# Mode products of a Fourier layer: images innermost, four weight buffers, weights loaded into both halves of the partitions

**Trace summary.** One profiled execution on the slowest core, in us unless ns is written; L12 is line 12 of the kernel. 1 busy time (PEld: TensorE's weight loads), 2 busy tenths in 40 slices (PEclk: granted clock), 3 DMA queues, 4 the chain that ended last, 5 costly groups with the idle time before them and its releaser, 6 DMA issues.

```text
span 7804.4 us, 327025 instructions
## 1 busy us (share of the span) xinstructions
PE 6405.6 (82%) x142381; PEld 4104.4 (53%) x142381; DVE 4871.4 (62%) x6972; ACT 4294.0 (55%) x4353; POOL 488.9 (6%) x271
## 2 busy tenths in 40 slices
PE   6799968888888788788888688888887999976766
PEld 4677733386666433586666333866664333334444
DVE  3377789914777799517777899147775222235555
ACT  2366655514777555216776555147776888853323
POOL 3300000041000000230000000410000000000000
PEclk8899999989999899999999999899999999988888
DMA  6677789898999899889999898989996333320000
GB/s 184 187 274 272 276 287 314 290 322 303 378 381 385 310 313 313 293 305 362 376 377 379 285 312 286 329 314 378 377 384 259 145 140 140 142 79 4 4 4 4
DMA packets 473101, 2042.36 MB, mean 262 GB/s; under 512 B 63568, under 2 KB 261072, under 8 KB 378832
## 3 DMA queue, kind: packets, MB, share of 16 engines
q1 hardware_dynamic: 472912, 2039.60, 72.3%
HBM read 1261.45 MB, written 775.95 MB: 261 GB/s over the span
## 4 chain that ended last, share of the span: by engine, by line
issue 65%; PE 19%; POOL 5%; DMA 5%; ACT 4%; DVE 2%; ACTq 0%; SPq 0%; POOLq 0%; DVEq 0%
PE ps L859 5%; DMA arena<-field 4%; POOL arena L650 3%; POOL arena L649 2%; PE ps L781 2%; PE ps L868 2%; ACT arena L1272 2%; ACT arena L1366 2%; PE ps L788 1%; DVE arena L1741 1%; PE ps L875 1%; PE ps L805 1%; ACT arena L1345 0%; PE ps L757 0%; PE ps L1122 0%
## 5 line engine op out<-in xcount | busy, mean ns | idle before, releaser
L1272 ACT ACTIVATE arena<-arena,norm 128x1024 f32<-128x1024 f32 x1024 | 1225.2, 1234 | 458.8 <-DMA arena<-field 458.2
L1345 ACT ACTIVATE arena<-ps,small 128x1024 f32<-128x1024 f32 x1024 | 1081.4, 1106 | 586.2 <-PE ps L788 530.0
L1681 DVE BATCH_NORM_STATS2 stats_ax<-arena 128x512 f32 (+1 forms) x2048 | 1263.4, 682 | 210.9 <-ACT arena L1345 210.8
L1279 ACT ACTIVATE arena<-arena,norm 128x1024 f32<-128x1024 f32 x784 | 909.5, 1232 | 703.5 <-DMA arena<-field 680.6
L788 PEld LDWEIGHTS ps<-cst,arena 32*64 32x64 f32 x65536 | 799.4, 134 | 453.5 <-issue 390.0
L781 PE MATMUL ps<-arena,pw 64*64 64x512 f32 x6144 | 817.4, 640 | 250.2 <-ACT arena L1345 244.0
L1614 DVE STREAM_TRANSPOSE arena<-arena 128x1024 f32<-128x1024 f32 x784 | 907.0, 1229 | 29.4 <-ACT arena L1279 29.4
L788 PE MATMUL ps<-cst,arena 32*64 32x64 f32 x65536 | 849.0, 236 | 44.4 <-issue 44.4
L673 PE MATMUL ps<-arena,cst 64*32 64x512 f32 x6272 | 598.6, 593 | 312.7 <-DVE arena L1628 312.7
L689 PE MATMUL ps<-arena,cst 32*32 32x256 f32 x25088 | 753.3, 380 | 39.7 <-issue 21.8
L757 PE MATMUL ps<-arena 128*128 128x128 f32 x3072 | 678.3, 389 | 127.9 <-POOL arena L650 65.1
(11 more groups left out here) (324 smaller groups left out, 6278.8 us busy)
## 6 DMA issues: line engine op xcount, KB each, us to landing
arena<-field SPq DMA_DIRECT2D x448, 2048.0 KB, 9.3
field<-arena SPq DMA_DIRECT2D x256, 2048.0 KB, 12.4
products<-arena SPq DMA_DIRECT2D x128, 1024.0 KB, 5.9
arena<-products SPq DMA_DIRECT2D x256, 512.0 KB, 12.7
spectra<-arena SPq DMA_DIRECT2D x192, 512.0 KB, 4.0
arena<-spectra SPq DMA_DIRECT2D x24, 4096.0 KB, 16.4
arena<-in_wr SPq DMA_DIRECT2D x64, 512.0 KB, 7.1
arena<-in_wi SPq DMA_DIRECT2D x64, 512.0 KB, 8.7
```

What stands on the lines that cost most here:

```text
L1272: act.activation(v, v, func, bias=norm[:, 1:2], scale=norm[:, 0:1]).then_inc(s_h.sem, 1)
L1279: act.activation(a_x[buf][:, cols], a_y[buf][:, cols], func, bias=norm[:, 1:2], scale=norm[:, 0:1]).then_inc(a_h.sem, 1)
L1345: act.activation(c_o[1 - buf][:, o:o + 2 * BANK], ps[:, bank:bank + 2, :].rearrange("p a b -> p (a b)"), ACT.Identity, bias=layer_bias).th ...
L1681: dve.bn_stats(stats[:, (p - 1) * 8 + n, :], c_o[1 - buf][:, n * BANK:(n + 1) * BANK]).then_inc(c_bn.sem, 1)
```

**Starting point.**

| | before |
|---|---|
| time, median of 3 runs | 7788.44 us (7787.14 to 7804.98) |
| profiled execution: time | 7806.27 us |
| profiled execution: span | 7804.4 us |
| PE / PEld busy | 6405.6 us (82%) / 4104.4 us (53%) |
| DVE / ACT / POOL busy | 4871.4 us (62%) / 4294.0 us (55%) / 488.9 us (6%) |
| DMA moved | 2042.36 MB, mean 262 GB/s |
| spectra load L501 | 24 DMAs of 4096 KB, 16.4 us from issue to landing |
| weight loads L495, L496 | 64 each of 512 KB, 7.1 and 8.7 us |
| products store L507 | 128 of 1024 KB, 5.9 us |

**Computes.**

```python
def _spectral_conv(h, w1, w2):
    xf = jnp.fft.rfft2(h)
    top = jnp.einsum('bixy,ioxy->boxy', xf[:, :, :M1, :M2], w1)
    bot = jnp.einsum('bixy,ioxy->boxy', xf[:, :, -M1:, :M2], w2)
    of = jnp.zeros(xf.shape, dtype=xf.dtype)
    of = of.at[:, :, :M1, :M2].set(top)
    of = of.at[:, :, -M1:, :M2].set(bot)
    return jnp.fft.irfft2(of, s=(h.shape[-2], h.shape[-1]))
for l in range(LAYERS):
    sc = _spectral_conv(h, w1r[l] + 1j * w1i[l], w2r[l] + 1j * w2i[l])
    pw = jnp.einsum('bihw,oi->bohw', h, pw_w[l]) + pw_b[l][None, :, None, None]
    y = sc + pw
    mean = y.mean(axis=(0, 2, 3), keepdims=True)
    var = y.var(axis=(0, 2, 3), keepdims=True)
    y = (y - mean) * jax.lax.rsqrt(var + EPS)
    y = y * gamma[l][None, :, None, None] + beta[l][None, :, None, None]
    h = jax.nn.gelu(y, approximate=False)
```

**Change tried.**

- Weights: four buffers in place of two. Four DMAs of 512 KB bring a pair: (wr, wi) into partitions 0 to 63 and (wi, wr) into 64 to 127. GpSimd only negates wi in place, one instruction for a row in place of two.
- Spectra in layers 1 to 3: chunks of 32 images (1 MiB) go into the two halves of a spare tile, and VectorE and ScalarE each copy half of every chunk into the spectra buffer with the images innermost. One chunk is copied after each row's results.
- Early loads: the first two weight pairs of layers 1 to 3 are issued at the start of the forward transform, the first two chunks of spectra in the midst of it.

The diff, cut to its core:

```diff
@@ buffers and semaphores @@
-        b_d, b_w, b_o = [bd0, bd1], [bw0, bw1], [bo0, bo1]
+        b_d, b_o = [bd0, bd1], [bo0, bo1]
+        b_w_early = sb("b_w_early", [128, 4096])
+        b_w = [b_w_early[:, :], stats_ax[:, 0:4096], bw0, bw1]
-        b_wl = dma_sem("b_wl", 2, 0)
-        b_wn = sem("b_wn", 2, 0)
-        b_mm = sem("b_mm", 4, 20, "tensor")
+        b_wl = dma_sem("b_wl", 4, 0, bufs=4)
+        b_wn = sem("b_wn", 1, 0)
+        b_mm = sem("b_mm", 4, 28, "tensor")
@@ SP @@
+            chunks = spectra.rearrange("k p (q b) m -> k q p (b m)", q=4)
+                def load_w(k, buf):
+
+                    sp.wait_ge(*b_mm.at(xbase + 2 * k - 7))
+                    sp.sem_inc(sp_turns, 1)
+                    wv = b_w[buf].rearrange("p (x r n) -> p x r n", x=2, r=2)
+                    for r, real, imag in ((0, "wr", "wi"), (1, "wi", "wr")):
+                        sp.dma_start(wv[0:64, :, r], w_pairs[real][layer, k]).then_inc(b_wl.sems[buf], 16)
+                        sp.dma_start(wv[64:128, :, r], w_pairs[imag][layer, k]).then_inc(b_wl.sems[buf], 16)
+
+                def load_chunk(k, q):
+                    g = 4 * k + q
+                    for copied in (z_ev, z_ea):
+                        sp.wait_ge(*copied.at(xbase + g - 2))
+                        sp.sem_inc(sp_turns, 1)
+                    buf = q % 2
+                    sp.dma_start(x_part[:, 2048 * buf:2048 * buf + 2048], chunks[k, q]).then_inc(b_ld.sems[buf], 16)
...
                 if func is ACT.Gelu:
                     first = a_base(layer)
+                    sp.wait_ge(*n_dve.at(layer))
+                    sp.sem_inc(sp_turns, 1)
+                    load_w(0, 0)
+                    load_w(1, 1)
...
+                    stored_by(NP // 2 - 1)
+                    load_chunk(0, 0)
+                    load_chunk(0, 1)
                     a_slot(NP - 3, 1, True)
...
                 if func is ACT.Gelu:
-                    for buf in range(2):
-                        sp.wait_ge(*a_st.of((layer - 1) * NP + NP - 2 + buf, buf))
-                        sp.sem_inc(sp_turns, 1)
-                    load_d(0, 0)
...
+                    load_w(2, 2)
+                    load_w(3, 3)
+                    stored_by(3 * NP // 4 - 1)
+                    load_chunk(0, 2)
+                    stored_by(NP - 1)
+                    load_chunk(0, 3)
+                    load_chunk(1, 0)
+                    load_chunk(1, 1)
...
                 with sp.Fori(0, NX // 8 - 1) as j:
                     for v in range(8):
                         store(8 * j + v, v % 2)
                         if v % 2 == 1:
-                            load_w(4 * j + v // 2 + 2, v // 2 % 2)
-                        if v % 4 == 3 and func is ACT.Gelu:
-                            load_d(2 * j + v // 4 + 2, v // 4)
+                            load_w(4 * j + v // 2 + 4, v // 2)
+                        if func is ACT.Gelu:
+                            load_chunk(2 * j + (v + 6) // 4, (v + 2) % 4)
@@ GpSimd @@
-                        none = zero[0:64, 0:1].to_broadcast([64, M2 * C])
-                        pool.tensor_tensor(wv[64:128, 0], none, wv[0:64, 1], ALU.subtract).then_inc(b_wn.sem, 1)
-                        pool.tensor_tensor(wv[64:128, 1], none, wv[0:64, 0], ALU.add).then_inc(b_wn.sem, 1)
+                        none = zero[64:128, 0:1].to_broadcast([64, M2 * C])
+                        pool.tensor_tensor(wv[64:128, 0], none, wv[64:128, 0], ALU.subtract).then_inc(b_wn.sem, 1)
@@ TensorE @@
                         if v % 4 == 0:
-                            pe.wait_ge(*b_ld.of((layer - 1) * (NX // 4) + 2 * j + v // 4, v // 4))
+                            pe.wait_ge(*z_ev.at(xbase + x + 3))
+                            pe.wait_ge(*z_ea.at(xbase + x + 3))
                         pe.wait_ge(*b_wn.at(xbase + x))
-                        dv = b_d[v // 4].rearrange("p (b y x) -> p x y b", b=B, y=M2)
+                        dv = b_d[v // 4].rearrange("p (y x b) -> p x y b", b=B, y=M2)
@@ VectorE (ScalarE has the same with [:, 1]) @@
+            def chunk_copy(turn, buf, q):
+                dve.wait_ge(*b_ld.of(turn, q % 2))
+                dve.tensor_copy(b_d[buf].rearrange("p (m q e b) -> p e q m b", q=4, e=2, b=16)[:, 0, q], 
+                                    x_part[:, 2048 * (q % 2):2048 * (q % 2) + 2048].rearrange("p (e b m) -> p e m b", e=2, b=16)[:, 0]).then_inc(z_ev.sem, 1)
...
-                    with dve.Fori(0, NX // 2) as j:
-                        for u in range(2):
-                            b_evac(xbase + 2 * j + u, u, 4 * u)
+                    for q in range(4):
+                        chunk_copy((layer - 1) * NX + q, 0, q)
+                    with dve.Fori(0, NX // 8 - 1) as j:
+                        for v in range(8):
+                            b_evac(xbase + 8 * j + v, v % 2, 4 * (v % 2))
+                            chunk_copy((layer - 1) * NX + 8 * j + v + 4, 1 - v // 4, v % 4)
```

More of the change, by code:

```diff
@@ L168, in of @@
     def of(self, turn, buf):
-        return self.sems[buf], turn * (8 * self.dmas) + (self.credit + 16 * self.dmas - 8 * self.dmas * buf)
+        share = 16 * self.dmas // len(self.sems)
+        return self.sems[buf], turn * share + (self.credit + 16 * self.dmas - share * buf)
 def build(nc, B, ins, consts, out, spectra, products, field, x_spectra):
@@ L185, in build, with dma_sem @@
         sems = []
-        def dma_sem(name, dmas=1, credit=0, owner="sync"):
-            s = DmaSem([ctx.enter_context(nc.semaphore(f"{name}{b}")) for b in range(2)], dmas, credit)
+        def dma_sem(name, dmas=1, credit=0, owner="sync", bufs=2):
+            s = DmaSem([ctx.enter_context(nc.semaphore(f"{name}{b}")) for b in range(bufs)], dmas, credit)
             if credit:
@@ L278, in build @@
         z_mm = [sem(f"z_mm{g}", 4) for g in range(4)]
-        z_ev = sem("z_ev", 4)
-        z_ea = sem("z_ea", 4)
+        z_ev = sem("z_ev", 1, 1, "vector")
+        z_ea = sem("z_ea", 1, 1, "scalar")
         a_ld = dma_sem("a_ld", 1, 0)
@@ L463, in one, with stored_by @@
                 base = layer * NP
+                xbase = layer * NX
+                def load_w(k, buf):
[12 more added lines that the diff above has]
+                    sp.dma_start(x_part[:, 2048 * buf:2048 * buf + 2048], chunks[k, q]).then_inc(b_ld.sems[buf], 16)
+                def stored_by(p):
+                    for b in range(2):
+                        sp.wait_ge(*a_st.of((layer - 1) * NP + p - 1 + b, b))
+                        sp.sem_inc(sp_turns, 1)
                 if func is ACT.Gelu:
                     first = a_base(layer)
+                    sp.wait_ge(*n_dve.at(layer))
+                    sp.sem_inc(sp_turns, 1)
+                    load_w(0, 0)
+                    load_w(1, 1)
                     def a_load(p, buf):
@@ L487, in one @@
                     a_slot(NP, 0, False)
-                xbase = layer * NX
-                def load_w(k, buf):
-                    sp.wait_ge(*b_mm.at(xbase + 2 * k - 3))
-                    sp.sem_inc(sp_turns, 1)
[L494 to L501, removed]
                 def store(x, buf):
@@ L507, in store @@
                     sp.dma_start(prod_w[x], b_o[buf][0:B, :].rearrange("p (g n) -> p g n", g=2)).then_inc(b_st.sems[buf], 16)
-                load_w(0, 0)
                 if func is ACT.Gelu:
-                    for buf in range(2):
-                        sp.wait_ge(*a_st.of((layer - 1) * NP + NP - 2 + buf, buf))
-                        sp.sem_inc(sp_turns, 1)
-                    load_d(0, 0)
-                else:
[L515 to L520, removed]
+                    load_w(2, 2)
[6 more added lines that the diff above has]
+                    load_chunk(1, 1)
+                else:
+                    for k in range(4):
+                        load_w(k, k)
+                        if k < 2:
+                            load_x(k, k)
                 with sp.Fori(0, NX // 8 - 1) as j:
@@ L534, in one @@
                     store(NX - 8 + v, v % 2)
-                    if v in (1, 3):
-                        load_w(NX // 2 - 2 + v // 2, v // 2 % 2)
+                    if v < 2 and func is ACT.Gelu:
+                        load_chunk(NX // 4 - 1, v + 2)
                 for b in range(2):
@@ L641, in one @@
             def one(layer, func):
-                with pool.Fori(0, NX // 4) as j:
-                    for v in range(4):
+                with pool.Fori(0, NX // 8) as j:
+                    for v in range(8):
                         wv = b_w[v // 2].rearrange("p (x r n) -> p x r n", x=2, r=2)[:, v % 2]
                         if v % 2 == 0:
-                            pool.wait_ge(*b_wl.of(layer * (NX // 2) + 2 * j + v // 2, v // 2))
-                        none = zero[0:64, 0:1].to_broadcast([64, M2 * C])
-                        pool.tensor_tensor(wv[64:128, 0], none, wv[0:64, 1], ALU.subtract).then_inc(b_wn.sem, 1)
```

(35 more changed lines are left out.)

**Outcome.** The edit cost 2.7% of the run time.

The kernel became slower: 8006.55 us (7997.35 to 8011.95, 4 runs) against 7794.3 us (7787.14 to 7804.98, 4 runs), a ratio of 1.027 with a 95% interval of 1.0252 to 1.0288. The profiled spans are 8008.0 and 7804.4 us, 203.6 us apart.

The account below looks back on a forecast made before the run. DMA was taken to bound the mode products of layers 1 to 3. Three layers at 28 us gave 84 us, less a little for fewer waits: 7860 us, range 7700 to 7940.

Parts of the forecast that it names:

- layer 0: Layer 0's mode products: DMA slack, 0.69 busy, is used up by the second weight copy; cost about nothing.
- 28 us a layer: Layers 1 to 3: mode products end 22 us later, early loads add 6 us more a layer.
- the price of a pair: Mode products, layers 1 to 3: 2 MiB weight pair costs about 8.6 us, not 4.8; phase ends 22 us later.
- the early loads: Forward transform, layers 1 to 3: they stand ahead of the third field block ScalarE awaits; 6 us more a layer.
- PE and GpSimd: Mode products: strided weights leave PE, GpSimd's work halves; neither ends a step when DMA is full.
- The other side: Halves load together, pair 5.2 us; three phases and layer 0 each gain 25 us: 7690 us; chance of faster 0.32.

**Why the prediction missed.**

**The main cause, and it was foreseen.** The weights are loaded a second time, into the other half of the partitions, by DMAs that each touch 64 partitions: 220 GB/s in their stretches, where DMAs over all 128 run at 420. With the weights loaded once and everything else of the change kept, the kernel took 7747.49 us in place of 8006.55: the second copy costs 259 us, and the rest of the change gains 47 us on the 7794.8 us of before. With the same bytes in DMAs of 128 partitions it took 7762.39 us, and the kernel before, given nothing of the change but the second copy, took 8027.45 us (one run). The direction, slower, was forecast with a chance of 0.56. The size was not: 7860 us was forecast, with 7940 as the upper bound. The forecast fell short mainly in two places: by 60 us in layer 0, and by 72 us in layers 1 to 3, where 28 us a layer were forecast and 50 to 53 measured.

**The step that failed: layer 0.** It was put at "about nothing", because its DMA engines were busy for only 0.69 of the time. It lost 59.9 us. Idle DMA engines show that bytes are not the bound; they say nothing of a small load that stands behind large ones. In layer 0 SP issues, for each four rows, four loads of 64 KB right behind a store of 1 MiB and a weight pair, and PE needs them one step later. The pair grew from 1 to 2 MiB, all of it in loads into 64 partitions, and two pairs stand between one set of small loads and the next, as before. So PE's six waits for these loads went from 22.9 to 105.7 us, while the DMA share was still only 0.76. Of the 82.8 us, 31.9 stand in the place of PE's waits for GpSimd's weights, which are gone; the other 51 are most of the loss. With these loads alone issued three stores earlier, layer 0's products ended at 322.4 us in place of 389.9 and the kernel took 7937.0 us (one run).

**Right in kind, too small: the price of a pair.** The forecast was 8.6 us for 2 MiB in place of 4.8, on the guess that the loads of the two halves overlap a little, though twice the measured 4.8 is 9.6. No overlap shows: the rate in the slow stretches is 220 to 224 GB/s, 9.5 us for a pair, and two steps take 19.6 us against the 19 forecast. On 14 pairs that is some 13 us a layer. The mode products of layer 1 grew by 41.3 us where 22 were forecast. Part of the rest is the start: two weight pairs stand ahead of the last chunks of the first block, and PE's first step comes 31 us after the last spectra store in place of 19. The end of the phase was not measured apart. The Trainium skill states both rules. Its page "SBUF — State Buffer", section "Door 1: The DMA port swizzle", says that partitions 0 to 63 reach 8 of 16 ports, with about 218 GB/s as the limit; the traces agree, with 218 GB/s before (1 MiB in 4.8 us) and 220 after. Its page "DMA: Bandwidth & Descriptors", section "Rules for kernel authors", says of two transfers to disjoint halves that "they serialize" and advises one transfer of 128 partitions; the runs agree, with 220 GB/s for halves in turn and 420 for the full width.

**Right in kind, too small: the early loads.** They were priced at 6 us a layer. In layer 1 they stand ahead of the third field block, for which ScalarE now waits 18.46 us in place of 4.71, and the forward transform grew by 11.8 us. Two pairs at 9.5 us are 19 us of queue. With the weights loaded once the same early loads leave the forward transform at 545.1 us, against 543.7 before.

**Right in the main: PE and GpSimd.** The forecast gave nothing for their shorter work, as DMA was full. The images innermost cut PE's records in layer 1 from 226.1 to 135.18 us, and GpSimd's busy time fell from 488.9 to 252.4 us, and yet the kernel became slower: with the second copy the DMA queue sets the step. Before, PE was nearly as tight: busy for 0.88 of the steady stretch of layer 1, and idle there only for the weights. The rest of the change, without the second copy, took two steps from 15.8 to 14.9 us; how much of that is PE's is open.

**The other side.** The prediction's strongest way to a gain was that the loads of both halves run together at the full rate, with 7690 us. They did not. DMAs over 128 partitions do give that rate, with two steps at 15.0 us, but 7762 us in all, 72 more than was put on it: layers 1 to 3 gained 22, 10 and 13 us in place of 25 each, and layer 0 lost 8 us in place of gaining 25.

**What to carry to other kernels.**

Before a load is doubled to spare an engine, find out from the trace what the queue does in that stretch: if the DMA share is near 1, every byte is paid for, and in these runs a byte into 64 partitions cost twice. If data must reach both halves, lay the source out so that one DMA writes all 128 partitions. And a low DMA share does not make a longer queue free: look for the small load that something waits for one step later, and issue it ahead of the large ones.

**What the runs showed of the hardware.**

- Two halves of the partitions, loaded in turn by neighbouring DMAs of one queue, do not share the time: 220 to 224 GB/s with all 16 engines shown busy. The share of busy time does not tell a fast queue from a slow one (1.03 at 322 GB/s, 1.02 at 420 GB/s); the rate beside it does.
- TensorE's clock fell in the waits. While PE waits 22 us for a chunk, the granted clock falls from 1.00 to 0.50 (1.2 GHz), and 3 us of work at 0.50 hold 16 records, against 29 at 1.00. In layers 1 to 3 no cost of it shows, as the DMA queue sets the step. In layer 0 it does: after a wait of 17.76 us the next matmuls took 2.09 and 5.27 us, where the same ones take 1.14 and 3.84 at full clock.
- Stationary matrices read with their columns 64 elements apart cost PE about 221 ns a record (28.24 us for 128, granted clock 0.92 in that stretch); side by side they cost 114 ns (7.20 us for 63, granted clock 1.00).
